# Five decay tiles in PSUM banks, and four small jobs at other steps of a fused scan kernel

## The diff under test

Units 8 to 12 had their decays in the SBUF ring and now have them in banks 0, 1, 3, 6 and 7, with waits for the earlier users of these banks. Decays 12 and 13 are issued up to two steps earlier. VectorE's copy of the sums goes from step 6 to 7, ScalarE's exponentials of them from 6 to 9, and VectorE's two jobs behind those from 8 to 11. The last four output steps of the image before go from steps 10-13 to 12-15. TensorE issues C.B of a chunk before the first rows of the next chunk at the same step. The softplus of the next image's first half, with the delta*x product behind it, goes from steps 42, 43 to 43, 44, and the group variance of the image after that goes one step later.

```diff
@@ -77,11 +77,12 @@
 BSTAGE = IMB + 2
 SSD_AT = 13
 SSD_LAST = 9
+CSUM_AT = 7
 PRE_AT = SSD_AT + 2 * (NCH - 1) + SSD_LAST
 P1_AT = (4, 5, 6, 7)
 EARLY_AT = 41
 
-END_AT = (38, 10)
+END_AT = (38, 12)
 END_STEPS = 4
 
 
@@ -132,13 +133,16 @@
     return i // HU * NB + unit(i)[1]
 
 
-FRONT_UNITS, LEAD_UNITS = 8, 12
+FRONT_UNITS, LEAD_UNITS = 10, 14
+MIDDLE_BANKS = {10: 3, 11: 6, 12: 7}
 
 
 def decay_bank(i):
 
     if i < FRONT_UNITS:
         return (0, 1, None, None)[i % 4]
+    if i in MIDDLE_BANKS:
+        return MIDDLE_BANKS[i]
     if i >= 38:
         return i % 2
     return 6 + i % 2 if 31 <= i < 36 else None
@@ -795,7 +799,7 @@
                         second_half(b, s, par)
                     if first:
                         first_block(b + 1, s)
-                    if more and s == EARLY_AT + 4:
+                    if more and s == EARLY_AT + 5:
                         group_rstd(b + 2, 0)
 
             group_rstd(0, 0)
@@ -898,7 +902,7 @@
                 for u, at in enumerate(CONV_AT):
                     if s == at + 1:
                         copy_conv(n, u)
-                if s == 6:
+                if s == CSUM_AT + 2:
                     act.wait_ge(csum_ready.sem, csum_ready.at(n, 1))
                     nc.scalar.activation(lndt[:, :, :], lndt[:, :, :], ACT.Ln).then_inc(lndt_ready.sem, 1)
                     nc.scalar.activation(cexp[:, :, :, :], csum[:, :, :, :], ACT.Exp).then_inc(cexp_ready.sem, 1)
@@ -984,6 +988,10 @@
                 free = DECAY_BEFORE[i]
                 if free >= 0 or prev:
                     act.wait_ge(scanned.sem, scanned.at(n, free + 1))
+                if first and DECAY_HOME[i] == B_CSUM:
+                    act.wait_ge(csum_ready.sem, csum_ready.at(n + 1, 1))
+                if first and i in MIDDLE_BANKS and DECAY_HOME[i] in CONV_BANKS[2]:
+                    act.wait_ge(conv_done.sem, conv_done.at(n + 1, 6))
                 if first and i == 31:
                     act.wait_ge(row_exp.sem, row_exp.at(n + 1, NRB * NCH))
                 if first and i == 38:
@@ -1183,13 +1191,13 @@
                     step(softplus(dtx[:, :, :], dte[:, :, :], dtl[:, :, :], dtu[:, :, :], dt0[:, :, :], step))
                     nc.vector.tensor_tensor(da0[:, :, :], dt0[:, :, :], bc(aneg0[:, :].unsqueeze(1), [P, NCH, NH]),
                                             ALU.mult).then_inc(da_ready.sem, 1)
-                if s == 6:
+                if s == CSUM_AT:
                     step(nc.vector.tensor_scalar(lndt[:, :, :], dt0[:, :, :], TINY, None, ALU.max))
                     dve.wait_ge(cs_ps.sem, cs_ps.at(n, 1))
                     step(nc.vector.tensor_copy(csum[:, :, :, :].rearrange("p a c h -> p (a c h)"),
                                                bank[B_CSUM][:, 0:2 * NCH * NH]))
                     nc.vector.tensor_tensor(wend[:, :, :], csum[:, 1, :, :], csum[:, 0, :, :], ALU.subtract).then_inc(csum_ready.sem, 1)
-                if s == 8:
+                if s == CSUM_AT + 4:
                     dve.wait_ge(lndt_ready.sem, lndt_ready.at(n, 1))
                     nc.vector.tensor_tensor(ncs[:, :, :], lndt[:, :, :], csum[:, 0, :, :], ALU.subtract).then_inc(ncs_ready.sem, 1)
                     dve.wait_ge(wexp_ready.sem, wexp_ready.at(n, 1))
@@ -1248,9 +1256,9 @@
                     if h:
                         step(channel_stats(x1b[par], 1, 0))
                         channel_moments()
-                if s == PRE_AT + 6:
+                if s == PRE_AT + 7:
                     softplus_piece(n, 0, step)
-                if s == PRE_AT + 7:
+                if s == PRE_AT + 8:
 
                     dve.wait_ge(delta_ready.sem, delta_ready.at(n, 1))
                     dve.wait_ge(p1_copied.sem, p1_copied.at(n, K_XA))
@@ -1320,7 +1328,7 @@
                         loaded_stats(b + 2, early)
                     if more and s == EARLY_AT + 2:
                         group_deviation(b + 2, 0, early)
-                    if more and s == EARLY_AT + 3:
+                    if more and s == EARLY_AT + 4:
                         group_variance(b + 2, 0)
                 assert not first or step.done == DVE_STEPS, step.done
 
@@ -1533,17 +1541,19 @@
                     mm(bank[B_CSUM][:, 0:w], upper[:, :], da0[:, :, :].rearrange("p c h -> p (c h)"), True, True)
                     mm(bank[B_CSUM][:, w:2 * w], ones[:, :], da0[:, :, :].rearrange("p c h -> p (c h)"), True, True).then_inc(cs_ps.sem, 1)
 
+                c = chunk_at(s, 2)
+                if c >= 0:
+                    b_by_c(n, c)
                 c = chunk_at(s, 0)
                 if c >= 0:
                     if c == 0:
                         pe.wait_ge(csum_ready.sem, csum_ready.at(n, 1))
                         pe.wait_ge(conv_done.sem, conv_done.at(n, 2 * len(CONV_ORDER)))
+                        if again is not None:
+                            pe.wait_ge(scanned.sem, scanned.at(n - 1, max(MIDDLE_BANKS) + 1))
                     if c >= 1:
                         pe.wait_ge(row_exp.sem, row_exp.at(n, NRB * c - 1))
                     rows(n, c, 0)
-                c = chunk_at(s, 2)
-                if c >= 0:
-                    b_by_c(n, c)
                 for stage, job in ((2, own_state), (6, gate), (4, output_by_token), (8, projected)):
                     c = chunk_at(s, stage)
                     if c >= 0 and (stage != 2 or c < NCH - 1):
@@ -1646,7 +1656,7 @@
                     if end:
                         if scan and s == END_AT[1]:
 
-                            pe.wait_ge(scanned.sem, scanned.at(b, 8))
+                            pe.wait_ge(scanned.sem, scanned.at(b, FRONT_UNITS))
                         if not scan and s == END_AT[1]:
 
                             pe.wait_ge(scanned.sem, scanned.at(b - 1, UNITS))
@@ -1667,7 +1677,7 @@
                     if more and s == EARLY_AT + 1:
                         pe.wait_ge(p1_copied.sem, p1_copied.at(b + 1, 4))
                         group_means(b + 2, 0)
-                    if more and s == EARLY_AT + 2:
+                    if more and s == EARLY_AT + 3:
                         group_variances(b + 2, 0)
 
             group_means(0, 0)
```

## The computation

```python
x = x + L0(_gn(x))        # _gn: group norm, 32 groups
x = x + L1(_gn(x))
# L0: in-projection; 3x3 depthwise conv + silu; dt = softplus(..)
dA_cs = cumsum(dt * A)                                   # within a chunk
att   = (C . B) * exp(dA_cs_i - dA_cs_j) * dt_j          # causal
y     = att @ x + C @ carried_state * exp(dA_cs) + D * x
out   = (layernorm(y) * z) @ out_proj_w.T
# L1: projection; delta = softplus(..)
h_t = exp(delta_t * A) * h_{t-1} + (delta_t * x_t) * B_t # over 1024 tokens
y_t = h_t . C_t + D * x_t
out = y @ W_out.T + b_out
```

## The kernel as it stood

| | |
|---|---|
| median of 3 runs | 3320.96 us (3317.16 to 3329.24) |
| span of the profiled execution | 3318.1 us |
| TensorE (PE) busy | 2745.2 us, 83% |
| VectorE (DVE) busy | 2732.5 us, 82% |
| ScalarE (ACT) busy | 1935.1 us, 58% |
| GpSimd (POOL) busy | 1813.3 us, 55% |
| VectorE idle before the copy of the cumulative sums (L1189), until TensorE | 71.2 us, 16 times |
| VectorE idle before the attention product (L1158), until TensorE | 56.5 us, 16 times |
| VectorE idle before softplus (L1104), until ScalarE | 48.9 us, 33 times |
| VectorE idle before delta*x (L1257), until ScalarE | 25.5 us, 15 times |

### Profiler output for the unedited kernel

One profiled execution on the slowest core, in us unless ns is written; L12 is line 12 of the kernel. 1 busy time (PEld: TensorE's weight loads), 2 busy tenths in 40 slices (PEclk: granted clock), 3 DMA queues, 4 the chain that ended last, 5 costly groups with the idle time before them and its releaser, 6 DMA issues. The chain is left out here.

```text
span 3318.1 us, 60972 instructions
## 1 busy us (share of the span) xinstructions
PE 2745.2 (83%) x20064; PEld 1384.3 (42%) x20064; DVE 2732.5 (82%) x4350; ACT 1935.1 (58%) x4169; POOL 1813.3 (55%) x1620
## 2 busy tenths in 40 slices
PE   2878888888888888888888888889788888888855
PEld 1444535354352634435253453535345353533510
DVE  1358979888897988889888898988889798888987
ACT  1647475574747657475664747556474755747442
POOL 2116555564655556465555655556565555646576
PEclk8989899998989989899998999989898998989966
DMA  1123141422414142141423315152231414224131
GB/s 37 41 75 95 49 141 55 135 82 75 115 51 135 60 123 95 49 136 50 127 74 101 102 45 150 39 143 74 88 105 48 140 55 138 80 68 118 45 111 55
DMA packets 107438, 290.89 MB, mean 88 GB/s; under 512 B 26605, under 2 KB 28249, under 8 KB 107097
## 3 DMA queue, kind: packets, MB, share of 16 engines
q1 hardware_dynamic: 107096, 286.70, 28.9%
HBM read 181.83 MB, written 39.85 MB: 67 GB/s over the span
## 5 line engine op out<-in xcount | busy, mean ns | idle before, releaser
L782 POOL TENSOR_TENSOR hc<-hst,bcrep 128x512 f32<-128x512 f32 x768 | 1185.7, 1544 | 771.7 <-DVE hst L1292 751.2
L1341 PE MATMUL bank<-hc,sel 128*32 128x512 f32 x1536 | 441.9, 660 | 158.3 <-POOL hc L782 158.3
L1292 DVE TENSOR_TENSOR_SCAN hst<-dec,wr 128x512 f32<-128x512 f32 x320 | 501.9, 1569 | 49.1 <-ACT dec L993 30.4
L1279 DVE TENSOR_TENSOR wr<-durep,bcrep 128x512 f32<-128x512 f32 x768 | 514.0, 669 | 6.0 <-DMA bcrep<-bc_rows 6.0
L993 ACT ACTIVATE bank<-durep,aneg 128x512 f32<-128x512 f32 x304 | 209.1, 689 | 439.8 <-DVE hst L1292 380.0
L877 ACT ACTIVATE ssd<-bank,ncs 128x128 f32<-128x128 f32 x1536 | 439.2, 388 | 15.4 <-PE bank L1341 14.9
L993 ACT ACTIVATE dec<-durep,aneg 128x512 f32<-128x512 f32 x464 | 332.6, 730 | 111.8 <-DVE hst L1292 91.2
L1341 PE MATMUL bank<-xna,wt0a 128*128 128x128 f32 (+2 forms) x1024 | 317.0, 402 | 40.3 <-DVE xnb L1100 32.9
L1292 DVE TENSOR_TENSOR_SCAN hst<-bank,carry,wr 128x512 f32<-128x512 f32 x240 | 307.2, 1280 | 12.2 <-ACT bank L993 0.3
L1341 PE MATMUL bank<-ssd,wcv 64*32 64x512 f32 (+1 forms) x6144 | 311.6, 549 | 0.0
L1158 DVE TENSOR_TENSOR ssd<-ssd,bank 128x1536 f32<-128x1536 f32 x128 | 224.5, 1754 | 97.4 <-PE bank L1341 56.5
(11 more groups left out here) (194 smaller groups left out, 4862.7 us busy)
## 6 DMA issues: line engine op xcount, KB each, us to landing
durep<-scratch SPq DMA_DIRECT2D x192, 512.0 KB, 3.9
bcrep<-bc_rows SPq DMA_DIRECT2D x128, 512.0 KB, 4.5
ssd<-stage SPq DMA_DIRECT2D x384, 140.4 KB, 2.9
ssd<-bcst SPq DMA_DIRECT2D x128, 74.4 KB, 2.5
xa<-in_x_dram SPq DMA_DIRECT2D x16, 512.0 KB, 3.7
scratch<-u SPq DMA_DIRECT2D x32, 256.0 KB, 2.1
scratch<-delta SPq DMA_DIRECT2D x32, 256.0 KB, 2.4
out_dram<-x1a SPq DMA_DIRECT2D x16, 512.0 KB, 4.9
```

The costliest lines, as they stand in the source:

```text
L782: nc.gpsimd.tensor_tensor(hc[:, i % CRING, :], hst[:, i % HRING, :], bcrep[:, g, 1, :], ALU.mult).then_inc(hc_ready.sem, 1)
L1279: nc.vector.tensor_tensor(wr[:, i % WRING, :], durep[:, j % SLOTS_DU, 1, :], bcrep[:, g, 0, :], ALU.mult).then_inc(w_made.sem, 1)
L1292: nc.vector.tensor_tensor_scan(hst[:, i % HRING, :], decay_of(i), wr[:, i % WRING, :], carry[:, g:g + 1] if hf else 0.0, ALU.mult, ALU.add ...
L1341: return nc.tensor.matmul(out, lhsT, rhs, start=start, stop=stop, skip_group_check=True)
```

## Forecast, written ahead of the run

VectorE's list was taken to bound the kernel. Per pass, 5 us ahead of the chunks plus 2 us for softplus minus 0.5 us for the reload gave 6.5 us x 15 = 97 us: 3224 us, range 3175 to 3290 us.

## On the chip

New time over old: 1.0089, so slower.

The changed kernel takes 3350.29 us (3347.99 to 3355.62, 4 runs), against 3320.27 us for the kernel before on the same chip (4 runs): ratio 1.0089, 95% interval 1.0071 to 1.0107. It is 30 us slower. The profiled execution has a span of 3346.3 us, 28 us above the span shown before.

A forecast was written before the change was run, and what follows sets the result against it.

The forecast's parts named there:

- C.B ahead of the next chunk's rows: Before the first attention product: with the convolution done earlier, it takes most of VectorE's 2.73 us wait.
- the later start of the store and reload: Delta's store and reload start no earlier, and the next pass may wait for them: minus 0.5 us a pass.
- Softplus one step later: On VectorE, a scan and a product (1.9 us) go into waits of 2.95 and 2.03 us: about 2 us gained.
- The forecast's way to a slower kernel: Output matmuls and bank waits delay chunks' first rows; later softplus delays the reload: 2 us a pass net, 3350 us; slower 0.06.
- Five scans shortened by 0.75 us: VectorE's scans with decays in banks, 2.03 to 1.28 us: 3.8 us a pass, if ScalarE and TensorE keep up.
- The sums, the output matmuls and the last convolution: Ahead of the chunks: about 2 us from the wait before the sums' copy, and the 1.94 us wait before unit 13.
- the part ahead of the chunks: Scans, sums, convolution and C.B terms all end at the first attention product: 5 us a pass counted of their 10.5.

## Looking back

### Why the prediction was wrong

The forecast was a gain of 97 us, 3224 us; the kernel took 3350 us, 30 us more than before. Its bound was right: VectorE runs through the chunks almost without a gap, and what is won ahead of them reaches the end (3.4 us a pass there, 51 us in all, with C.B and softplus put back). Two steps failed. It counted C.B ahead of the next chunk's rows as a gain and priced nothing for it in the chunks, where it cost 41 to 56 us; and it priced the later start of the store and reload at 0.5 us a pass, so that softplus came out as a gain of 22 us, where it cost 25 to 40 us.

**The main cause: C.B ahead of the next chunk's rows.** C.B is the matmul of a chunk's C and B, and the rows are the transposes of the cumulative sums that open the next chunk. The forecast counted the new order as a gain, since VectorE waited 2.73 us for C.B before the first attention product. It looked at the first chunk alone, and the order holds for all eight. From the third on, C.B must wait until ScalarE has copied an earlier chunk's transposed y out of the same bank, and TensorE executes in order: the rows that used to fill this wait now stand behind it. TensorE's waits for that copy rose from 58.8 to 120.3 us. The transposes of y behind the rows came late, and VectorE, which has no slack in the chunks, waited about 0.7 us for them in each of five chunks (60.7 us in 81 waits, 3.5 us in 7 before). From the first to the eighth attention product the pass grew from 71.9 to 75.8 us. The reordering alone, in the kernel before, cost 56 us (3376.5 us). The changed kernel with C.B back behind the rows took 3309.6 us, 41 us less and faster than before. With C.B first only in the two chunks where it doesn't wait for that copy it took 3292.0 us, so the cost is this wait.

The Trainium skill's page "PSUM — Partial Sum Buffer", in its section on engine and sequencer instructions, says that matmuls start and complete in program order; the trace agrees, as the rows start right behind C.B's wait of 1.34 us. Its section on bank collisions says to guard PSUM by bank and quadrant, even where two engines touch different columns. By that rule the wait can't be dropped while C.B and the transposed y share a bank. No run here shows what would happen without it.

Nor was the gain that was forecast at the first chunk there: with C.B first in the kernel before, that product waited for ScalarE's exponentials instead and started at 62.02 us of the pass, not earlier than 61.75. Only with the convolution earlier is it worth 0.5 us a pass (60.42 against 60.93 us).

**Softplus one step later.** The forecast was 2 us won in VectorE's waits and 0.5 us lost in the reload. The direction was wrong. The product delta*x came 3.5 us closer to the next pass (8.2 us ahead of it, 11.7 before), and it opens the chain of store and reload that the next pass's decays need. ScalarE's waits for this reload grew from 22.0 to 106.7 us, and VectorE's for B's rows, which are reloaded behind it on the same queue, from 6.0 to 29.4 us. The first softplus of a pass came 2.7 us later. From the eighth attention product to the next pass only 0.2 us was won. With softplus, delta*x and the group variance put back one step the changed kernel took 3325.7 us, 25 us less; with C.B put back too it took 3269.8 us, 40 us less than with C.B alone put back. The part is worth minus 25 to minus 40 us, where plus 22 (1.5 us x 15) was forecast. The group variance went back in the same run and wasn't tried apart; that the cost is delta*x's is read from the reload waits, which went back to 16.3 and 6.3 us.

The forecast's way to a slower kernel named this reload wait, and its 3350 us is what was measured. That the number was hit is luck: its other half, output matmuls and bank waits that hold up the chunks' first rows, isn't what happened. With C.B and softplus put back, and the banks and the later output matmuls kept, the kernel took 3269.8 us.

**Five scans shortened by 0.75 us.** The scans did become shorter, 2.03 to 1.22 us, and VectorE's busy time fell by 49 us. But these scans were not on the path once the other parts had moved. With C.B and softplus put back the kernel takes 3269.8 us with the five decays in banks and 3273.8 us with the decays in SBUF: 4 us, not the 57 us (3.8 us x 15) of the term, and the intervals overlap. The shorter scans ran into longer waits, 3.66 us for ScalarE's logarithm, which the change itself had moved behind a convolution's copies, and 3.48 us for TensorE before the first attention product (1.99 and 0.47 us with the long scans).

**The sums, the output matmuls and the last convolution.** What is left when the banks and the two costs are taken out is 47 us faster than the kernel before (3273.75 against 3320.34 us), 3.3 us of each pass between its start and the first attention product (58.46 against 61.75 us). The steps named for it are seen in the traces: the wait before the copy of the sums fell from 71.2 to 41.2 us in total, the 1.94 us wait before the scan of unit 13 is gone (0.18 us), and the last convolution starts at 39.3 us of a pass (1626.03 - 1586.77, in the kernel with the two costs put back), where it started at 43.7 us (1649.95 - 1606.23). TensorE before, and in that kernel:

```profile
1647.73 2.08 PE L1341 MATMUL bank<-x1a,ident 128*128 128x512 f32 x2
...
1649.95 5.49 PE L1341 MATMUL bank<-ssd,wcv 64*32 64x512 f32 x96
```

```profile
1626.03 5.38 PE L1349 MATMUL bank<-ssd,wcv 64*32 64x512 f32 x96
...
1632.32 1.13 PE L1349 MATMUL bank<-x1a,ident 128*128 128x512 f32 x2
```

How much of it belongs to the sums and how much to the later output matmuls was not tried. The forecast's 5 us a pass for the whole of this part is near the 3.8 us that the changed kernel won there. The nearness is in part luck: the largest of its terms, 3.8 us for the scans, was worth 0.3 us a pass (4 us over 15), and it fits only because the terms were taken to overlap.

So the terms in the order of the forecast, in us over 15 passes: the part ahead of the chunks 75 forecast, about 51 measured (3320.4 - 3269.8, with C.B and softplus put back); softplus 22 forecast, minus 25 to minus 40 measured; and the chunks, for which nothing was forecast, minus 41 to minus 56.

### What to carry to other kernels

On an in-order engine, an instruction that is moved forward takes its wait along, and holds up all that used to run inside it. Before moving one, look up its wait in every iteration, not only in the one where it looked late, and see what filled it.

A wait of a few us on the busiest engine is no room for a later start if the result opens a chain of store and reload: measure the distance from that result to its last consumer, in the next iteration.

A shorter instruction on a busy engine is worth what the next wait on that engine leaves of it; read which engine ends that wait before multiplying by the count.

### What the runs showed of the hardware

The time of the same scan depends on where its decay stands and on what GpSimd does. With the decay in a bank all 384 scans of the changed kernel took under 1.35 us; of the 384 with the decay in SBUF, 67 took over 1.9 us, and 133 of 464 in the kernel before. The Trainium skill's page "SBUF — State Buffer", section "SBUF: two separate sides", says that a VectorE operation with two inputs in SBUF and a GpSimd operation that reads SBUF exclude each other on a shared port pair. The traces agree. In the kernel before, each of the 133 scans over 1.9 us starts while GpSimd multiplies a unit's states (L782). Of the 257 scans with a decay in SBUF that start outside such a product none is over 1.35 us, and of the 139 with a decay in a bank that start inside one none is. Here the scan that starts at 1648.11 and takes 2.03 us starts inside the product of 1647.52. Of GpSimd's one-column copies 184 take over 1 us and 200 less; 182 of the long ones start while a scan with its decay in SBUF runs, and 198 of the short ones while no scan does:

```profile
1646.22 1.11 POOL L785 COPY carry<-hst 128x1 f32<-128x1 f32 x1
1647.52 1.55 POOL L782 TENSOR_TENSOR hc<-hst,bcrep 128x512 f32<-128x512 f32 x1 [0.18 <-DVE hst L1292]
...
1697.73 0.18 POOL L785 COPY carry<-hst 128x1 f32<-128x1 f32 x1
```

These are rows of the kernel before. Busy time that such an exclusion adds is real busy time in the profile, and here removing it from five scans a pass gained about 4 us, with overlapping intervals, where 57 us had been forecast.
